# Two attention layers: another order of the steps within a round

## The edit

Both tables of side steps, `slots`, are written anew: from three places in a round to two. A round was: pair, side steps, pair, side steps, pair, pv, pair, side steps, extra maxima. It is now: pair, pair, side steps, pv, pair, pair, extra maxima, side steps. In layer 0 chunks 2 and 3 of the next block start in rounds 0 and 2 instead of 2 and 5. In layer 1 chunk 0 moves from round 0 to round 15 of the block before, chunk 1 and the first stack to round 0, and chunks 2 and 3 to the ends of rounds 7 and 8.

```diff
@@ -81,18 +81,19 @@
         plan += maxima(0, 8) + guards(1) + maxima(8, 16) + chunks(1, 0) + maxima(16, 32) + [("shift", 0, 0)] + chunks(1, 1) + [("stack", 1, 0)]
         plan += maxima(32, lead)
         slots = [
-            lambda b: ([], [("guard", b + 2, 0)], []),
-            lambda b: ([("heads", b - 1, 3)], [("guarded", b + 2, 0)], [("guard", b + 2, 1)]),
-            lambda b: ([("out", b - 1, 0)], [("guarded", b + 2, 1)], [("chunk", b + 1, 2)]),
-            lambda b: ([("shift", b, 1)], [("turn", b + 1, 2)], [("proj", b - 1, 0)]),
-            lambda b: ([("heads", b, 0)], [("clamp", b + 1, 2)], [("mend", b - 1, 0), ("proj", b - 1, 1)]),
-            lambda b: ([("chunk", b + 1, 3)], [("turn", b + 1, 3)], [("mend", b - 1, 1)]),
-            lambda b: ([("clamp", b + 1, 3), ("stack", b + 1, 1)], [("norm", b - 1, 0)], [("pick", b + 1, 0)]),
-            lambda b: ([("heads", b, 1)], [("gate", b + 1, 0), ("norm", b - 1, 1)], [("gate_v", b + 1, 0)]),
-            lambda b: ([("gate_p", b + 1, 0)], [("gate_m", b + 1, 0)], [("chunk", b + 2, 0)]),
-            lambda b: ([("turn", b + 2, 0)], [("shift", b + 1, 0)], [("clamp", b + 2, 0)]),
-            lambda b: ([("heads", b, 2)], [("chunk", b + 2, 1)], [("turn", b + 2, 1)]),
-            lambda b: ([("clamp", b + 2, 1), ("stack", b + 2, 0)], [("value", b + 1, 0)], [("value", b + 1, 1)]),
+            lambda b: ([], [("chunk", b + 1, 2)]),
+            lambda b: ([("heads", b - 1, 3)], [("turn", b + 1, 2)]),
+            lambda b: ([("out", b - 1, 0), ("clamp", b + 1, 2)], [("chunk", b + 1, 3)]),
+            lambda b: ([("shift", b, 1)], [("turn", b + 1, 3)]),
+            lambda b: ([("clamp", b + 1, 3), ("stack", b + 1, 1), ("heads", b, 0)], [("proj", b - 1, 0), ("guard", b + 2, 0)]),
+            lambda b: ([("guarded", b + 2, 0), ("guard", b + 2, 1), ("pick", b + 1, 0)],
+                       [("mend", b - 1, 0), ("proj", b - 1, 1), ("guarded", b + 2, 1)]),
+            lambda b: ([("mend", b - 1, 1)], [("gate", b + 1, 0)]),
+            lambda b: ([("heads", b, 1), ("norm", b - 1, 0), ("gate_v", b + 1, 0)], [("chunk", b + 2, 0)]),
+            lambda b: ([("gate_p", b + 1, 0), ("gate_m", b + 1, 0), ("norm", b - 1, 1)], [("turn", b + 2, 0)]),
+            lambda b: ([("clamp", b + 2, 0), ("shift", b + 1, 0)], [("chunk", b + 2, 1)]),
+            lambda b: ([("heads", b, 2)], [("turn", b + 2, 1)]),
+            lambda b: ([("clamp", b + 2, 1), ("stack", b + 2, 0), ("value", b + 1, 0)], [("value", b + 1, 1)]),
         ]
 
         ahead = {0: [("fetch", 0, 0)], 3: [("split", 0, 0), ("split", 0, 1)], 4: [("logits", 0, 0), ("split", 1, 0)],
@@ -103,24 +104,24 @@
     else:
         plan += [("xt", 0, 0), ("xt", 0, 1)] + chunks(0, 0, 1) + [("stack", 0, 0)]
         plan += chunks(0, 2, 3) + [("stack", 0, 1), ("value", 0, 0), ("value", 0, 1), ("xt", 1, 0), ("xt", 1, 1)]
-        plan += maxima(0, 32) + [("shift", 0, 0)] + maxima(32, lead)
+        plan += maxima(0, 12) + chunks(1, 0) + maxima(12, 32) + [("shift", 0, 0)] + maxima(32, lead)
         slots = [
-            lambda b: ([("chunk", b + 1, 0)], [], []),
-            lambda b: ([("heads", b - 1, 3)], [], [("chunk", b + 1, 1)]),
-            lambda b: ([("out", b - 1, 0), ("stack", b + 1, 0)], [], []),
-            lambda b: ([("proj", b - 1, 0)], [], []),
-            lambda b: ([("proj", b - 1, 1)], [], [("chunk", b + 1, 2)]),
-            lambda b: ([("heads", b, 0)], [], [("norm", b - 1, 0)]),
-            lambda b: ([("shift", b, 1)], [], [("norm", b - 1, 1)]),
-            lambda b: ([("chunk", b + 1, 3)], [], []),
-            lambda b: ([("value", b + 1, 0), ("stack", b + 1, 1)], [], []),
-            lambda b: ([("heads", b, 1)], [], []),
-            lambda b: ([("value", b + 1, 1)], [], []),
-            lambda b: ([("xt", b + 2, 0)], [], []),
-            lambda b: ([("xt", b + 2, 1)], [], []),
-            lambda b: ([("heads", b, 2)], [], []),
-            lambda b: ([("shift", b + 1, 0)], [], []),
-            lambda b: ([], [], []),
+            lambda b: ([], [("chunk", b + 1, 1), ("stack", b + 1, 0)]),
+            lambda b: ([], [("heads", b - 1, 3)]),
+            lambda b: ([], [("out", b - 1, 0)]),
+            lambda b: ([], [("proj", b - 1, 0)]),
+            lambda b: ([], [("proj", b - 1, 1)]),
+            lambda b: ([("norm", b - 1, 0)], [("heads", b, 0)]),
+            lambda b: ([("norm", b - 1, 1)], [("shift", b, 1)]),
+            lambda b: ([], [("chunk", b + 1, 2)]),
+            lambda b: ([], [("chunk", b + 1, 3), ("stack", b + 1, 1)]),
+            lambda b: ([], [("heads", b, 1)]),
+            lambda b: ([], [("value", b + 1, 0)]),
+            lambda b: ([], [("xt", b + 2, 0), ("xt", b + 2, 1)]),
+            lambda b: ([], [("value", b + 1, 1)]),
+            lambda b: ([], [("heads", b, 2)]),
+            lambda b: ([], [("shift", b + 1, 0)]),
+            lambda b: ([], [("chunk", b + 2, 0)]),
         ]
 
         ahead = {r: [("convert", r - 6, 0)] for r in range(6, 6 + F_CH)}
@@ -131,11 +132,11 @@
         for r in range(rounds):
             side = [[step for step in part if 0 <= step[1] < B and step not in taken] for part in slots[r](b)]
             if b == B - 1:
-                side[2] += ahead.get(r, [])
+                side[1] += ahead.get(r, [])
             units = maxima(64 * b + lead + 2 * (32 * r // rounds), 64 * b + lead + 2 * (32 * (r + 1) // rounds))
             before = [("pv", (b * rounds + r - 1) // rounds, (r - 1) % rounds)] if b or r else []
-            plan += [("score", b, 4 * r)] + units[0:1] + side[0] + [("score", b, 4 * r + 1)] + units[1:2] + side[1]
-            plan += [("score", b, 4 * r + 2)] + units[2:3] + before + [("score", b, 4 * r + 3)] + units[3:4] + side[2] + units[4:]
+            plan += [("score", b, 4 * r)] + units[0:1] + [("score", b, 4 * r + 1)] + units[1:2] + side[0] + before
+            plan += [("score", b, 4 * r + 2)] + units[2:3] + [("score", b, 4 * r + 3)] + units[3:4] + units[4:] + side[1]
     plan += [("pv", B - 1, rounds - 1)] + after[0] + [("heads", B - 1, 3)] + after[1] + [("out", B - 1, 0)] + after[2]
     for i in range(2):
         plan += [("proj", B - 1, i)] + [("mend", B - 1, i)] * rope
```

## The program it belongs to

```python
h = nan_to_num(x)
Q, K, V = proj(wq), proj(wk), proj(wv)            # layer 1: + biases
Q, K = rope(Q), rope(K)                           # layer 0 only
scores = einsum('bhqd,bhkd->bhqk', Q, K) / 4
scores = where(cam, scores, neg)                  # layer 0: keys 0..50 and 256..511 only
probs = softmax(scores)
V[e+1:] += V[e] * mask / rb                       # layer 0 only, e = 256, mask from the last query's probs
out = einsum('bhqk,bhkd->bhqd', probs, V) @ wo.T
x = layernorm(x + out)
# layer 0: mixture of 32 experts, top 8; layer 1: gated FFN of 1024; each with residual and layernorm
```

## Where the time went without the edit

| | before |
|---|---|
| median of 3 runs | 1347.87 us (1339.3 to 1354.29) |
| profiled execution, its own time | 1346.5 us |
| its span | 1344.7 us |
| mean granted TensorE clock | 0.911 |
| busy PE / PEld / DVE / ACT / POOL | 1170.6 / 753.0 / 820.4 / 479.6 / 179.1 us |
| chain that ended last | PE 68%, DVE 15%, DMA 5%, ACT 3%, issue 3%, POOL 3% |

### Its profile

One profiled execution on the slowest core, in us unless ns is written; L12 is line 12 of the kernel. 1 busy time (PEld: TensorE's weight loads), 2 busy tenths in 40 slices (PEclk: granted clock), 3 DMA queues, 4 the chain that ended last, 5 costly groups with the idle time before them and its releaser, 6 DMA issues.

```text
span 1344.7 us, 16280 instructions
## 1 busy us (share of the span) xinstructions
PE 1170.6 (87%) x5872; PEld 753.0 (56%) x5872; DVE 820.4 (61%) x1674; ACT 479.6 (36%) x866; POOL 179.1 (13%) x121
## 2 busy tenths in 40 slices
PE   5589898989867899999999998669798989899996
PEld 2243343435436788888888887433343333268885
DVE  3465576575857666665765656466677778545444
ACT  0014454545422322222222222104465757742221
POOL 5411131121013000110110100410000000010000
PEclk9678998989558999999999999757899989999999
DMA  6631323331012332223223121073525253000000
GB/s 217 100 60 31 67 52 64 49 64 37 1 40 65 103 88 97 92 64 98 87 64 102 61 63 34 32 125 61 98 56 96 56 94 113 2 0 17 8 9 31
DMA packets 51601, 87.35 MB, mean 65 GB/s; under 512 B 11169, under 2 KB 20929, under 8 KB 50113
## 3 DMA queue, kind: packets, MB, share of 16 engines
q1 hardware_dynamic: 51520, 86.32, 26.8%
HBM read 68.57 MB, written 17.72 MB: 64 GB/s over the span
## 4 chain that ended last, share of the span: by engine, by line
PE 68%; DVE 15%; DMA 5%; ACT 3%; issue 3%; POOL 3%; SPq 2%; DVEq 0%; POOLq 0%; ACTq 0%
PE bank L1277 23%; PE bank L1286 13%; PE bank L1239 8%; PE bank L1224 8%; PE bank L1164 6%; DVE mx L966 4%; DMA ks<-park 3%; PE bank L1205 3%; SPq L498 2%; PE bank L1189 2%; PE bank L1249 1%; ACT probs L675 1%; PE bank L1268 1%; PE bank L1111 1%; DMA park<-st_lo 1%
## 5 line engine op out<-in xcount | busy, mean ns | idle before, releaser
L966 DVE TENSOR_REDUCE mx<-bank 128x1 f32<-128x307 f32 (+1 forms) x512 | 270.5, 575 | 94.9 <-PE bank L1205 93.0
L675 ACT ACTIVATE probs<-bank 128x512 f32<-128x512 f32 (+1 forms) x448 | 247.9, 593 | 193.6 <-PE bank L1224 191.0
L1205 PE MATMUL bank<-ks,qs 48*128 48x308 f32 (+1 forms) x512 | 203.5, 481 | 50.8 <-DMA ks<-park 29.9
L1224 PE MATMUL bank<-qs,ks 64*128 64x512 f32 (+1 forms) x448 | 189.9, 493 | 18.3 <-ACT probs L675 18.1
L1224 PEld LDWEIGHTS bank<-qs,ks 64*128 64x128 f32 (+1 forms) x448 | 74.5, 186 | 187.5 <-ACT probs L675 132.7
L1277 PE MATMUL bank<-x_th,m_hi 128*128 128x512 f32 x384 | 152.8, 398 | 6.6 <-DVE prod L1031 6.6
L716 ACT ACTIVATE silu<-bank 128x512 f32<-128x512 f32 x96 | 57.4, 598 | 282.6 <-PE bank L1277 282.5
L1277 PE MATMUL bank<-x_th,m_lo 128*128 128x512 f32 x384 | 152.2, 396 | 0.0
L1277 PE MATMUL bank<-x_tl,m_hi 128*128 128x512 f32 x384 | 150.8, 393 | 0.0
L1205 PEld LDWEIGHTS bank<-ks,qs 48*128 48x128 f32 x512 | 92.0, 206 | 96.4 <-DVE mx L966 50.3
L1031 DVE TENSOR_TENSOR prod<-bank,silu 128x512 f32<-128x512 f32 x96 | 66.2, 690 | 123.0 <-PE bank L1277 122.9
(11 more groups left out here) (166 smaller groups left out, 1672.6 us busy)
## 6 DMA issues: line engine op xcount, KB each, us to landing
qs<-park SPq DMA_DIRECT2D x96, 128.0 KB, 4.4
c_wide<-park_c SPq DMA_DIRECT2D x64, 192.0 KB, 2.8
m_raw<-in_moe SPq DMA_DIRECT2D x8, 1152.0 KB, 6.6
c_wide<-park_c SPq DMA_DIRECT2D x64, 128.0 KB, 2.9
park<-st_hi SPq DMA_DIRECT2D x24, 256.0 KB, 2.0
park<-st_lo SPq DMA_DIRECT2D x24, 256.0 KB, 2.3
ks<-park SPq DMA_DIRECT2D x48, 128.0 KB, 7.6
c_wide<-park_c SPq DMA_DIRECT2D x64, 64.0 KB, 2.7
```

The costliest lines, as they stand in the source:

```text
L675: nc.scalar.activation(probs[0:n, s % P_RING, :], score_b[s % SCORE_N][0:n, :], ACT.Exp, scale=HD ** -0.5).then_inc(L.exp_done, 1)
L966: V.reduce_max(mx[:, par, qt, h:h + 1], max_b[n % MAX_N][:, first:], AX).then_inc(L.max_done, 1)
L1205: mm(max_b[n % MAX_N][:, first:], qs[b % 2][rows, h // 2, qt * P:(qt + 1) * P], ks[b % 2][rows, h // 2, first:], start=True, stop=True).th ...
L1224: mm(score_b[s % SCORE_N][0:n, :], ks[b % 2][rows, h // 2, at:at + n], qs[b % 2][rows, h // 2, :], start=True, stop=True).then_inc(L.score ...
```

## Measured

Change in run time: +1.6%.

| | before | after |
|---|---|---|
| median | 1341.07 us (20 runs, 1332.73 to 1354.29) | 1366.34 us (20 runs, 1350.76 to 1379.87) |
| ratio to before, 95% interval | | 1.0162 [1.0137, 1.0187] |
| profiled execution, its own time | 1346.5 us | 1362.59 us |
| its span | 1344.7 us | 1360.7 us |
| attention of layer 0 (start to the first expert product) | 406.1 us | 414.0 us |

The kernel became 1.6% slower. The ratio is taken from fast executions alone: six of the 20 after, each over 1.5% above the fastest, count as slow, and with them the medians are 25 us apart. The stage lengths are differences of start times in the two traces; both attention stages are longer, and the other two moved by 0.8 us at most.

The account below looks back on a forecast made before the run. The prediction took TensorE to bound the kernel in both attention stages, the rest being mostly waits. It summed 7.3 + 10 + 7 + 3 - 5, about 22 us gained, to 1326 us, range 1304 to 1346 us.

Parts of the forecast that it names:

- About 10 of the 13.9 us of waits for the second layer's stacks go: Second layer's attention: of TensorE's three waits for stacked keys and queries, 13.9 us, about 10 us would go.
- The rest may stay, since chunks 2 and 3 move back.: Second layer's attention: what remains of the 13.9 us may stay, as chunks 2 and 3 move back up to three rounds.
- The first layer's 7.3 us go.: First layer's attention: TensorE's two waits for the stacked keys and queries, 7.3 us, would go.
- The 7.5 us of waits on maxima may grow by 5 us.: First layer: VectorE's longer runs of side steps ahead of the maxima may add 5 us to TensorE's 7.5 us of waits.
- the way to 1364 us: First layer: denser side steps stall VectorE half a microsecond or more a round, over 25 us in 48 rounds; slower by over 1%: 0.10.
- 7 us of low clock come back.: Both attention stages: some 7 us of TensorE's lower clock after stack waits, estimated at 2 us per wait, would go.
- 3 us of the waits on exponentials go.: Second layer's attention: with a break for ScalarE after each two scores, 3 us of the 9.1 us on exponentials would go.

## Looking back

### Why the prediction was wrong

It said 1326 us, a gain of 22 us; the kernel became slower, by a ratio of 1.0162 [1.0137, 1.0187], about 22 us. The main cause is that the new table of the second layer puts chunks 2 and 3 and the second stack a round too late, so that the maxima of each block's second half wait for a transfer that had been covered. With that layer's new order alone the kernel was 1.26% slower than before, [0.56, 1.96]; with these three steps one round sooner and nothing else changed the ratio was 1.0008 [0.9976, 1.0039], and with chunk 2 back in round 4 as well 0.9986 [0.9958, 1.0014]. The first layer's new order alone cost 0.34% [0.13, 0.56].

- **"About 10 of the 13.9 us of waits for the second layer's stacks go", since the transfers start 5 to 10 us sooner.** This is the step that failed. The three waits took 13.4 us after. The 13.4 us are one trace; in three more kernels with the new order in this layer, and chunk 2 behind those maxima, the three waits took 9.4, 11.2 and 11.3 us, and in three with the old order 12.4, 12.5 and 13.9 us, so at best a few us went. A wait begins when TensorE has run out of other work and ends when the transfer has landed. From the issue of the last `ks` transfer to the moment when TensorE needed it passed 1.8, 5.2 and 5.2 us before, and 3.0, 5.8 and 3.8 us after, against 8.2 to 9.0 us to land. The change took chunks 0 and 2 out of the rounds between a block's start and the maxima that need the stack: in block 1 rounds 0 to 5 took 32.9 us before and 28.1 us after, with a wait of over 3 us in both. In that block the transfer landed 28.3 us after the block's start before and 23.9 us after it in the change, and TensorE needed it at 25.1 and at 20.7 us: the transfer came 4.4 us sooner and so did the need. Between two kernels that differ in the place of chunk 2 alone, the three waits fell from 11.3 to 5.3 us with the chunk back in round 4.
- **"The rest may stay, since chunks 2 and 3 move back."** This was seen and not priced. It was no rest: the second halves had been covered without a wait, with 1.7 to 2.5 us to spare. Before, in the last block, the first of their maxima came 10.4 us after the last `ks` transfer of the stack had been issued, which landed at 7.8 us; after, TensorE was ready for it 5.6 us after the issue, waited 3.38 us, and the transfer had landed 8.9 us after the issue. The three new waits took 7.2 us, and two new ones for the shifts, also placed half a round later, 4.0 us. This is the term that the sum put at nothing, and it outweighs what went at the first halves. Moving chunks 2 and 3, the second stack and the shifts forward again took the kernel from a ratio of 1.0126 to 0.9989.
- **"The first layer's 7.3 us go."** Right: no wait for `ks` is left there.
- **"The 7.5 us of waits on maxima may grow by 5 us."** That VectorE's longer runs of side steps would cost waits on the three banks was right, and the size was off by four: they grew by 21 us, to 28.7 us in the same stretch. The price should have been taken at the fullest places. In round 5 a `guarded`, a `guard` and a `pick` stand together, in round 8 `gate_p`, `gate_m` and half a layer norm. Where they are full (round 5 of blocks 0 and 1, round 8 of blocks 1 and 2) each of these kept VectorE from the maxima for 4.0 to 4.1 us, and TensorE waited 3.6 to 4.0 us at each. With four of these steps moved into neighbouring places the waits over the whole stage fell from 42.2 to 29.2 us and the kernel by 0.6%. The prediction named this as the way to 1364 us, by the clamp close behind the turn and by guards, half a microsecond in every round; it came as about 4 us in a few rounds, and was the smaller part of the loss. That the measured 1366 us lies close to that 1364 us is chance.
- **"7 us of low clock come back."** They did not. TensorE's granted clock stood at half (1.2 of 2.4 GHz) for 99 us between 92 us and the end of the first attention stage before and for 121 us after, and for 31 and 41 us in the second, from 55 us after its start. In that stretch of the second layer after, it fell five times, each time within 2 us of the end of a wait for a DMA (waits of 5.30, 3.19, 4.94, 3.38 and 2.22 us); before, it fell near the ends of the three waits and once near the stage's end. The same product of a chunk took 1.98 us at the full clock and 3.78 us at half. Windows of the trace after, the first layer's rounds and the second's (start and end, length, busy us and count of PE, PEld, DVE, ACT, POOL, granted clock, DMA share, GB/s), and then the like stretches of the trace before:

```profile
93.00:389.00 296.00, 256.38 (x1183) 115.75 (x1181) 178.84 (x510) 132.91 (x257) 50.01 (x42) 0.83 0.24 45
...
928.00:1197.00 269.00, 237.49 (x1241) 96.56 (x1240) 180.88 (x337) 159.12 (x297) 11.42 (x12) 0.93 0.35 70
...
92.00:382.00 290.00, 260.07 (x1185) 114.13 (x1184) 178.60 (x511) 137.24 (x258) 50.57 (x42) 0.86 0.25 46
...
915.00:1180.00 265.00, 237.21 (x1244) 94.26 (x1242) 181.76 (x338) 160.72 (x299) 11.46 (x12) 0.95 0.37 73
```

  The Trainium skill, page "TensorE: Matmul & The Clock Gate", section "HAM oscillation — how this bites in real kernels", tells of a matmul kernel whose clock is throttled again at each DMA wait, and counts half of the throttled time as lost. The falls of the clock at the waits above agree with the first; by the second, 22 us more at half clock in the first stage would be at most 11 us, an estimate from that page, and no run here parts this from the waits themselves.
- **"3 us of the waits on exponentials go."** Right: 9.1 to 5.5 us in the second layer, and 5.5 to 1.0 us in the first. It was too small to matter.

The same account from all of TensorE's listed waits: from 30 to 390 us they took 53.1 us before and 61.6 us after, from 860 to 1200 us 46.7 and 52.0 us. That is 13.8 of the 16 us between the two traces. The order of the pairs itself, which gave the change its name, was harmless on balance: two kernels that have it in one layer each, the first layer with its heaps taken apart and the second with its chunks and stack moved back, are not slower than before (0.9973 and 0.9986).

### What to carry to other kernels

- A transfer is hidden by the work that stands between its issue and its use. Before moving an issue, list what stands between the two on the engine that will wait, before and after the move; if that work moves with the issue, the wait stays. The Trainium skill, page "DMA: Bandwidth & Descriptors", section "Rules for kernel authors", says to issue a DMA early, compute, and wait late. Here this held only where the computing stayed in between (waits of 11.3 us without chunk 2 there, 5.3 us with it).
- A transfer that shows no wait in the profile may be covered with little to spare, here with 1.7 to 2.5 us. Look at its slack, issue to first use against issue to landing, before anything is put later.
- When places for side steps are merged, sum each engine's work in each new place and compare it with what the other engines have there and with the buffers between them. The average over the stage told nothing: VectorE was busy for 60% of it and stopped TensorE for 4 us at a time.

### What the runs showed of the hardware

The second layer's order cost 10 us in the traces and 17 us (1.26%, interval 0.56 to 1.96%) in the timed runs, so the two do not contradict each other. Single executions of that kernel took from 1350.04 to 1366.08 us, with a mean granted clock of 0.908 down to 0.898; the executions of the kernel before on the same chip had 0.908 to 0.921. The slower executions of one and the same kernel thus had the lower clock, and one trace of it is a weak measure of its loss. Which of the two brings the other is not shown.

The granted clock stood at one of two levels, full or half, in every trace here. The last `ks` transfer of a stack landed 6.9 to 9.0 us after its issue at the first halves of five kernels, while what TensorE had to do in that time went from 1.8 to 7.5 us; so the order of the steps, more than the transfer, decided on the wait.
